# Rows turned once: attention stores them for the shared experts, and the routed experts share one block with the second half of the shared ones

**Profiler page.** How to read it: one execution, slowest core, us unless ns; L and a number is a source line. 1 busy time by engine, 2 the same in 40 slices (tenths; PEclk the granted TensorE clock), 3 DMA queues, 4 the chain that set the end, 5 groups by cost and what they waited for, 6 DMA issues and landing times. The chain is left out here.

```text
span 1473.4 us, 31692 instructions
## 1 busy us (share of the span) xinstructions
PE 1316.5 (89%) x10041; PEld 1111.7 (75%) x10044; DVE 709.3 (48%) x1504; ACT 723.8 (49%) x1290; POOL 719.6 (49%) x570
## 2 busy tenths in 40 slices
PE   4787888999999999968799799999999999969997
PEld 2676777878788888857677678888888877848886
DVE  3666767666666666646455522222222221216666
ACT  2565757777777776755345333333333333313332
POOL 1222534444445444534357476657564764224664
PEclk8898999999999999989999999999999999989998
DMA  6700020202020202052245455445444644233443
GB/s 211 240 2 1 16 80 16 79 14 78 14 78 17 75 21 71 21 133 68 88 134 170 145 208 170 163 152 185 145 160 140 210 143 150 82 96 101 143 143 114
DMA packets 97055, 157.69 MB, mean 107 GB/s; under 512 B 7512, under 2 KB 75096, under 8 KB 96864
## 3 DMA queue, kind: packets, MB, share of 16 engines
q1 hardware_dynamic: 61584, 98.91, 20.2%
q0 software_dynamic: 11008, 33.57, 7.1%
q10 hardware_dynamic: 24400, 24.39, 5.1%
HBM read 103.85 MB, written 52.99 MB: 106 GB/s over the span
## 5 line engine op out<-in xcount | busy, mean ns | idle before, releaser
L1842 POOL TENSOR_TENSOR w_hi<-raw,nought 128x1024 fp32r<-128x1024 f32 x62 | 117.4, 1894 | 153.5 <-DMA raw<-in_rw 143.1
L708 POOL TENSOR_SCALAR_AFFINE_SELECT A<-A 128x1536 f32<-128x1536 f32 x64 | 100.7, 1573 | 143.6 <-ACT A L642 143.5
L1982 DVE TENSOR_TENSOR r_prod<-r_U,r_act_g 128x512 f32<-128x512 f32 x84 | 58.1, 692 | 233.1 <-ACT r_act_g L1940 233.1
L1897 PE MATMUL r_D<-w_down,LG 128*128 x672 | 159.2, 380 | 1.7 <-ACT LG L1954 1.7
L1940 ACT ACTIVATE r_act_g<-r_G 128x512 f32<-128x512 f32 x84 | 50.2, 597 | 214.7 <-PE r_U L91 214.7
L1844 POOL TENSOR_TENSOR w_lo<-raw,w_hi 128x1024 fp32r<-128x1024 f32 x62 | 147.4, 2378 | 4.9
L1897 PEld LDWEIGHTS r_D<-w_down,LG 128*128 128x128 f32 x672 | 121.1, 190 | 15.3 <-issue 2.4
L688 POOL TENSOR_TENSOR qz<-qT,k_sums 128x512 f32<-128x512 f32 x33 | 42.1, 1275 | 133.0 <-DVE k_sums L769 133.0
L1277 POOL DMA_INDIRECT slot_rows<-f_sw_raw,slot_i x64 | 68.9, 1076 | 65.7 <-DVE slot_i L1390 32.8
L1976 DVE TENSOR_TENSOR x_lo<-r_X,x_hi 128x256 fp32r<-128x256 f32 x84 | 35.6, 424 | 124.0 <-ACT x_hi L1931 123.9
L642 ACT ACTIVATE A<-pS 128x1536 f32<-128x1536 f32 x64 | 92.2, 1441 | 0.0
(11 more groups left out here) (277 smaller groups left out, 3929.1 us busy)
## 6 DMA issues: line engine op xcount, KB each, us to landing
raw<-in_rw SPq DMA_DIRECT2D x64, 512.0 KB, 5.5
w_down<-in_rw SPq DMA_DIRECT2D x32, 512.0 KB, 3.8
slot_rows<-X SPq DMA_DIRECT2D x24, 512.0 KB, 5.9
r_rows<-slot_rows ACTq DMA_DIRECT2D x44, 256.0 KB, 2.9
slot_results<-LG ACTq DMA_DIRECT2D x42, 256.0 KB, 2.9
X<-in_x SPq DMA_DIRECT2D x8, 1024.0 KB, 12.2
f_sw_raw<-h_rows POOLq DMA_DIRECT2D x16, 512.0 KB, 4.4
out<-s_res SPq DMA_DIRECT2D x16, 512.0 KB, 3.1
```

The costliest lines, as they stand in the source:

```text
L708: pool.affine_select(out=a, in_=a, compare_op=ALU.is_ge, fill=0.0, base=0, pattern=[[0, 12], [1, P]], channel_multiplier=-1).then_inc(s["s ...
L1842: pool.tensor_tensor(w_hi[:, slot, w], raw[k][:, w], nought[:, :].broadcast_to([P, W3]), ALU.add).then_inc(w_lead, 1)
L1897: mm = pe.matmul(pD[:, 0:E], aT[k % 2][:, j, :], w_down[:, bass.ds(slot, 1), j * E:(j + 1) * E].rearrange("p a w -> p (a w)"), start=j == ...
```

**Old kernel.**

| what | value |
|---|---|
| median of 3 runs (lowest to highest) | 1474.88 us (1471.99 to 1475.6) |
| profiled execution: time, span | 1475.0 us, 1473.4 us |
| TensorE busy in the span, mean granted clock | 1316.5 us (89%), 0.961 |
| 10 to 645 us (attention): TensorE busy, clock | 555.61 us, 0.96 |
| 645 to 830 us (`shared_first`) | 157.38 us, 0.92 |
| 830 to 1305 us (`routed`) | 454.39 us, 0.98 |
| 1305 to 1318 us (seam) | 3.73 us, 0.74 |
| 1318 to 1459 us (`shared_last`) | 140.24 us, 0.99 |
| 1459 to 1474 us (end) | 5.12 us, 0.69 |
| first turn of `shared_first`, start and busy | 650.49 us, 1.97 us |
| first shared product of `shared_first`, start | 655.54 us |
| `split_by_expert` of 1,792 elements (ScalarE) | 8.46 us |
| copy of `h2T` in attention (ScalarE), x28 | from 167.5 to 634.1 us |
| 256 KB row loads and stores of `routed`, issue to landing | 2.9 us |

**Computes.**

```python
h = _layernorm(x, axis=-1) * (1 + ca) + sa
x = x + ga * _L0_attn_ref(h, W_qkv, W_out)
h = _layernorm(x, axis=-1) * (1 + cb) + sb
x = x + gb * _L0_ffn_ref(h, gate_w, shared..., routed...)
# _L0_ffn_ref, x of shape (8192, 256):
shared_out = _swiglu(x, shared_gate_w, shared_up_w, shared_down_w)   # inner width 512
logits = x @ gate_w
topk_ids, topk_val = argmax(logits), max(logits)
xs = x * sigmoid(topk_val)
routed_out = rows of xs, sorted by expert, through _swiglu of their expert, put back in order
return shared_out + routed_out
```

**Modification.** Attention's `h2T` is laid out by feature chunk and stored to a new DRAM tensor `h2_cols` after each copy; the last batch's is stored by `shared_first`. Both shared parts load these columns in place of rows, without turns, and split them out of SBUF. The turns' waits for `pT` are gone; placing waits for the pick before last. The copy that regroups `onehot` by expert writes its output in order and reads with a stride. `routed` and `shared_last` become one block, `experts`: the second shared half lies in buffers of the routed experts' weights, its first columns are loaded once all weights are split, its first two gate-and-up chunks stand in the last routed round, and the gathers wait for the last stores of results. `h2` itself is still stored for the scatter. The rest of the second shared half is as before under new names.

```diff
+    hT_d = nc.dram_tensor("h2_cols", [P, EC, N], F32).ap()
...
-            routed(nc, scope, locals())
-        with ExitStack() as scope:
-            shared_last(nc, scope, locals())
+            experts(nc, scope, locals())
...
-    h2T = sb("h2T", [P, 2, EC, P])
+    h2T = sb("h2T", [P, EC, 2 * P])
...
+                if not first and not last:
+                    for u in range(PB):
+                        wait(sp, "h2T_out", pairs(b - 1, u))
+                        sp.dma_start(hT_d[:, :, bass.ds(((b - 1) * TB + 2 * u) * P, 2 * P)],
+                                     h2T[:, :, :]).then_inc(h2T_stored, 16)
...
+            sp.wait_ge(h2T_stored, 16 * PB * (B - 1))
...
-                        mm = pe.transpose(pO[:, t * E + c * P:t * E + c * P + P], h2[u % 2][:, t, c * P:c * P + P], ident[:, :])
+                        mm = pe.transpose(pO[:, (c * 2 + t) * P:(c * 2 + t + 1) * P], h2[u % 2][:, t, c * P:c * P + P], ident[:, :])
...
-                        act.activation(h2T[:, :, :, :].rearrange("p t c l -> p (t c l)"), pO[:, :], ACT.Copy).then_inc(s["h2T_out"], 1)
+                        stored = (b - 1) * (16 * PB) + 16 * (i - 4)
+                        if not isinstance(stored, int) or stored > 0:
+                            act.wait_ge(h2T_stored, stored)
+                        act.activation(h2T[:, :, :].rearrange("p c l -> p (c l)"), pO[:, :], ACT.Copy).then_inc(s["h2T_out"], 1)
...
-    rows = [sb(f"rows{n}", [P, G, E]) for n in range(2)]
+    cols = [sb(f"cols{n}", [P, EC, G * P]) for n in range(2)]
...
             def load(k):
-                wait(sp, "turned", k - 1)
-                sp.dma_start(rows[k % 2][:, :, :], h2_t[:, k * G:(k + 1) * G, :]).then_inc(rows_in[k % 2], 16)
+                wait(sp, "hs_lo", k - 1)
+                sp.dma_start(cols[k % 2][:, :, :], hT_d[:, :, k * G * P:(k + 1) * G * P]).then_inc(cols_in[k % 2], 16)
+
+            def store(u):
+                wait(sp, "h2T_out", u + 1)
+                at = (T7 + 2 * u) * P
+                sp.dma_start(hT_d[:, :, at:at + 2 * P], h2T[u % 2][:, :, :]).then_inc(h2T_stored[u % 2], 16)
...
+            store(0)
+            store(1)
+            load(2)
+            store(2)
+            store(3)
+            for k in range(3, NG):
                 load(k)
+            for n in range(2):
+                sp.wait_ge(h2T_stored[n], 16 * PB // 2)
...
-            def turn(k):
-                pe.wait_ge(rows_in[k % 2], k // 2 * 16 + 16)
-                wait(pe, "hs_lo", k)
-                if k == 1:
-                    wait(pe, "h2T_out", 2)
-                    wait(pe, "chosen", 2)
-                if k == 2:
-                    wait(pe, "count_out", 1)
-                if k in (3, 4):
-                    wait(pe, "picked", 2 * k - 4)
-                for t in range(G):
-                    for c in range(EC):
-                        mm = pe.transpose(pT[:, c, t * P:t * P + P], rows[k % 2][:, t, c * P:c * P + P], ident[:, :])
-                mm.then_inc(s["turned"], 1)
...
             def place(q):
                 wait(pe, "bases_ready", 1)
+                wait(pe, "picked", q - 1)
...
             for k in range(NG + 1):
-                if k < NG:
-                    turn(k)
...
             def rows_lead(k):
-                wait(act, "turned", k + 1)
+                act.wait_ge(cols_in[k % 2], k // 2 * 16 + 16)
                 wait(act, "gu_done", chunks(k - 2, 3))
-                act.activation(h_hi[k % 2][:, :, :], pT[:, :, :], ACT.Copy).then_inc(s["hs_hi"], 1)
+                act.activation(h_hi[k % 2][:, :, :], cols[k % 2][:, :, :], ACT.Copy).then_inc(s["hs_hi"], 1)
...
             def h2T_copy(u):
                 wait(act, "h2_turned", u + 1)
                 wait(act, "lg_done", u - 1)
-                act.activation(h2T[u % 2][:, :, :, :].rearrange("p t c l -> p (t c l)"), pT[:, 0, :], ACT.Copy).then_inc(s["h2T_out"], 1)
+                if u >= 2:
+                    act.wait_ge(h2T_stored[u % 2], 16 * (u // 2))
+                act.activation(h2T[u % 2][:, :, :].rearrange("p c l -> p (c l)"), pT[:, 0, :], ACT.Copy).then_inc(s["h2T_out"], 1)
...
             def split_by_expert(n):
                 lo, hi = ((0, T7), (T7, NT))[n]
                 wait(act, "marked", (1, PB + 1)[n])
-                act.activation(by_expert[n][:, :].rearrange("p (x t) -> p t x", x=X), onehot[:, lo:hi, :], ACT.Copy).then_inc(s["split_out"], 1)
+                act.activation(by_expert[n][:, :].rearrange("p (x t) -> p x t", x=X), onehot[:, lo:hi, :].rearrange("p t x -> p x t"),
+                               ACT.Copy).then_inc(s["split_out"], 1)
...
+            norm2(0)
             for j in range(IC):
                 act.dma_start(dn(sw_raw, j), dn(sw_d, j)).then_inc(dn_in[j], 16)
-            norm2(0)
...
             def rows_rest(k):
                 wait(dve, "hs_hi", k + 1)
-                dve.tensor_tensor(h_lo[k % 2][:, :, :], pT[:, :, :], h_hi[k % 2][:, :, :], ALU.subtract).then_inc(s["hs_lo"], 1)
+                dve.tensor_tensor(h_lo[k % 2][:, :, :], cols[k % 2][:, :, :], h_hi[k % 2][:, :, :], ALU.subtract).then_inc(s["hs_lo"], 1)
...
-def shared_last(nc, scope, g):
-def routed(nc, scope, g):
+def experts(nc, scope, g):
...
+    pT, pY = (scope.enter_context(nc.psum_tensor(n, [P, 2, 512], F32)) for n in ("r_X_s_T", "r_AD_s_Y"))
+    pX = [pT[:, n, :] for n in range(2)]
+    pA, pD = pY[:, 0, :], pY[:, 1, :]
+    pY = pY[:, :, :].rearrange("p n (t e) -> p (n t) e", e=E)
+
+
+    def over(buf, n, e):
+
+        flat = buf[:, :, :].rearrange("p a w -> p (a w)") if len(buf.shape) == 3 else buf[:, :]
+        return flat[:, n * G * E:(n + 1) * G * E].rearrange("p (t e) -> p t e", e=e)
+
+    late_cols, got = [over(raw[0], n, G * P) for n in range(2)], [over(raw[1], n, E) for n in range(2)]
+    res, gated = [over(w_down, n, E) for n in range(2)], over(w_down, 2, E)
+    assert (X - 3) % SLOTS == SLOTS - 1
+    h_hi, h_lo = ([over(w_hi, 2 * SLOTS - 2 + m, G * P), over(w_lo, m, G * P)] for m in range(2))
+    a_hi, a_lo = ([over(w_lo, 4 + m, 512)[:, n, :] for n in range(2)] for m in range(2))
...
+            each_expert(sp, load)
+            sp.wait_ge(w_ready, 2 * X)
+            late_load(0, 0)
...
+            each_expert(pool, split, 1)
+            last_used = pool.value_load(rounds_i[0:1, 0:1], min_val=SURE - 1, max_val=STEPS - 1)
+            for h in range(U // 2):
+                pool.wait_ge(y_stored[h], last_used * 16 + 16)
+                apart(pool, noted, last_used)
+            for n in range(2):
+                group(0, n)
+            with pool.Fori(1, HB) as b:
+                for n in range(2):
+                    group(b, n)
...
+            def late_body(b, first, last):
+                for n in range(1 if last else 2):
+                    opened = first and n == 0
+                    if not first or n:
+                        late_gate_up(b, n - 1, 3)
+                        late_down(b, n - 1, 2)
+                    if not last and not opened:
+                        late_gate_up(b, n, 0)
+                    if not first or n:
+                        late_down(b, n - 1, 3)
+                    if not last:
+                        if not opened:
+                            late_gate_up(b, n, 1)
+                        late_down(b, n, 0)
+                        late_gate_up(b, n, 2)
+                        late_down(b, n, 1)
...
+                    if last and k < 2:
+                        late_gate_up(0, 0, k)
+                if last:
+                    wait(pe, "y_out", it * U)
             rounds(pe, body)
+            batches(pe, late_body)
...
+                    if last and k == 0:
+                        lead_rows(0, 0)
...
+                    if last and k == 1:
+                        silu(0, 0, 0)
+                        lead(0, 0, 0)
...
+            def lead_rows(b, n):
+                act.wait_ge(late_cols_in[n], b * 16 + 16)
+                late_wait(act, "gu_done", groups(b, n - 2, IC))
+                act.activation(h_hi[n][:, :, :], late_cols[n][:, :, :], ACT.Copy).then_inc(late["hs_hi"], 1)
...
+            batches(act, late_body)
...
+                    if last and k == 0:
+                        rest_rows(0, 0)
...
+            def rest_rows(b, n):
+                late_wait(dve, "hs_hi", groups(b, n))
+                dve.tensor_tensor(h_lo[n][:, :, :], late_cols[n][:, :, :], h_hi[n][:, :, :], ALU.subtract).then_inc(late["hs_lo"], 1)
...
+            batches(dve, late_body)
```

More of the change, by code:

```diff
@@ L520, in logits @@
                     for c in range(EC):
-                        mm = pe.matmul(pO[:, t * X:(t + 1) * X], h2T[:, t, c, :], gate[:, c, :], start=c == 0, stop=c == EC - 1)
+                        mm = pe.matmul(pO[:, t * X:(t + 1) * X], h2T[:, c, t * P:(t + 1) * P], gate[:, c, :], start=c == 0, stop=c == EC - 1)
                 mm.then_inc(s["lg_done"], 1)
@@ L913, in shared_first @@
     h2 = sb("h2", [P, TB, E])
```

(143 more changed lines are left out.)

218 lines of the change are left out of this document (44 added, 174 removed).

**Forecast.** The prediction took TensorE to bound the stretches that change (busy 140.24 of 141 us in the second shared half). Turns 11.2, first shared half 9 and seam 15, less 1 for attention, gave 34 us saved: 1441 us, range 1433 to 1452.

**Effect.** Run time went down by 1.1%.

The changed kernel takes 1458.18 us (median of 4 runs, 1457.12 to 1459.4), the kernel before in the same comparison 1475.19 us. The ratio is 0.9889, with a 95% interval of 0.9874 to 0.9904: faster by 17 us (1.1%), half of the 34 us that were forecast, and above the range. At a margin of 2% such a change counts as the same time, to which the prediction gave a chance of 0.03.

A forecast was written before the change was run, and what follows sets the result against it.

The forecast's parts named there:

- the turns: Both shared halves: 14 of 16 turns stand inside a full TensorE stream; removing them at 0.80 us each saves 11.2 us.
- the seam: From last routed to first shared product: 11.4 us between, some 3 of bubbles, about 1.5 of lower clock; net 15 us.
- the overlap with the draining round: Two gate-and-up chunks put into the draining last routed round remove some 3 us of drain bubbles.
- The first shared half: Weaker, later placing waits 4 us, shorter regrouping copy 3 us, no turn before the first product 2 us: together 9 us.
- The regrouping by expert: First shared half: ScalarE's 8.46 us copy, ahead of the one the logits await, gets shorter written in order; 3 us.
- counts and picks: First shared half: turns held TensorE 2.9 and 2.1 us until VectorE read the same PSUM; 4 us counted back.
- Attention: Added stores are small, each landing in about 3 us with a copy every 8; 0 gain, with 1 us of caution.
- the slower side: Attention's 28 copies each wait over 1.3 us for their stores, on the chain through the logits: 1480 us; chance 0.02.

**Why the prediction was wrong.**

The time fell by 17.0 us (1.1%, inside the margin of 2% that counts as the same) and not by 34. **The main cause of the measured outcome is that the turns were not on the chain that sets the pace where the groups of the shared halves follow one another.** Removing them took 0.80 us of work from TensorE at each group and gave nothing there: with 11 of them put back as dead work the kernel took 1458.46 us, against 1458.18 us without. What the change did gain, 17.9 us of the span, lies at the start and in the first groups of the first shared half and at the seam between the routed experts and the second. The seam was the other large miss: 8.7 us in place of 15.

**The step that failed first: "TensorE bounds the stretches that change: ... it is busy 140.24 of 141 us, so work taken from it there comes off the end", worth 11.2 us for 14 turns.** Measured for 11 of them, 0.3 us, which is inside the spread; the other three were not put back. The trace before held the answer. In the second half VectorE combines the early half of the output (2.45 us) ahead of the low split (the subtraction that makes the low part of the columns) that the next group's first product needs. In one of the groups that split ended at 1389.98 and the product began at 1390.04, and the product's weight load had waited 0.15 us for it; in all, six groups' weight loads waited 1.6 us for such splits. Engine and chain were level, and the busy share of one could not tell which of the two set the pace. With the turn away, the product waited 0.85 us for VectorE. With half of the gathers left out the five periods from group 2 to group 7 (each the time from one group's low split to the next) stayed, 90.42 us for 90.56; with the split and the last chunk moved ahead of the combining as well, they fell to 85.82 us, from 18.1 to 17.16 us each. With that order and all gathers the kernel took 1461.86 us, 3.7 us more than the change, since VectorE then waited 10.6 us for gathers. For the first half the prediction had no such busy share at all: there TensorE was busy for 157.38 of 185 us. ScalarE waits there for rows that it scales for the scatter, 22.7 us before and 22.6 us after. With the scaling left out, and these waits with it, three periods of its later groups fell from 57.75 to 50.16 us, and only then did a turn cost 0.89 us.

The Trainium skill, Perfetto Trace Analysis, section "Identifying the Most-Contended Engine", says that the matmul busy share is not a good measure of how close TensorE is to its limit, since pipelined matmuls look smaller in the trace, and it advises to look at the share of peak arithmetic and at the weight loads' busy share. By that rule 140 of 141 us is no proof of a bound; the trace agrees: weight loads were busy 121.19 of the same 141 us, and the groups ran 5% faster (17.16 us for 18.1) once the turns were gone, the gathers halved and VectorE's order changed.

**The seam, forecast 15 us: measured 8.7 us** (10.89 us up to the split of group 1, less 2.16 us ahead of the last round). The forecast took away the 11.4 us without a product between the last routed one and the first shared one, and they are gone. It failed in two steps. First, gathers: it said that their first sum was needed some 20 us later. It looked at the sum with the late half. The combining of the early half needs gathers too, and VectorE does it ahead of the split of group 1; VectorE waited 3.28 us for them and TensorE 4.09 us for the split. With half of the gathers left out that wait of TensorE fell to 1.48 us. So the overlap with the draining round, forecast at 3 us of bubbles and more, was worth little: with the opening chunks moved out of the last routed round the kernel took 1459.05 us, 0.9 us more and inside the spread, though its first late product started 10 us later. Second, no term stood for the entry to the last round: TensorE stood idle there for 4.59 us in place of 1.88 us. It stays at 4.89 us without the opening, so it comes with the single block, or with the code in it; what it is was not found. A further 1.56 us went in the period after group 1, and was not lost where the opening was moved out (17.97 us) or half of the gathers left out (17.96 us, for 19.53).

**The first shared half, forecast 9 us beside the turns: the sum came near, in part by luck.** The first product came 3.57 us earlier (forecast 2): 0.7 because attention ended earlier, 1.5 because the first load landed sooner after it, and 1.4 behind the landing, where the turn of 1.97 us had stood. Then 6.55 us more were gained up to group 4 (forecast 7, and 3.2 for the four turns there): 1.39 up to the split of group 1, 2.42 and 2.66 in the next two periods, 0.08 in the fourth. No run puts the turns of groups 1 to 3 back, so their share in it is not known. The regrouping by expert went from 8.46 to 3.33 us and the 4.9 us wait behind it vanished, but TensorE then waited 3.8 us for rows that GpSimd modulates. The waits for counts and picks, 2.9 and 2.1 us, are gone, while the wait for group 3's split grew from 5.35 to 8.8 us: ScalarE waits 8.5 us for a row load ahead of its part, as it did for 9.7 us before.

**Attention, forecast 0 with 1 us of caution: right.** Its last projection starts at 640.14 us (640.80 before) with 28 stores more, which landed 2.5 us (median) after their issue. The way in which the time was to end on the slower side, ScalarE's copies waiting for those stores, did not come about: none of the 28 copies shows such a wait.

The sum: 34.2 forecast, less 11.2 for the turns, less 6.3 for the seam, less 1.6 for the period behind it, and 2.7 more (1.0 of caution for attention that was not needed, 1.1 in the first half, 0.6 in the rest of it and at the end), come to 17.8, beside the 17.9 us between the spans.

**What to carry to other kernels.**

Before counting work taken from the busiest engine as time, look at the first instruction of the next step, its weight load included, and at what it needs. Here the other engine's result came 0.06 us before that start: two chains were level, and taking from one of them gave nothing. Test it cheaply in both directions: put the removed work back as dead work, and lighten the suspected chain. A chain freed may uncover a third of nearly the same length, as the gathers here, and then the right reordering makes the kernel slower (by 3.7 us here). Starting a stage early pays only if all that its second step needs comes early too.

**What the hardware showed that was not expected.**

- ScalarE's copy of 1,792 elements of 2 bytes took 8.46 us (4.7 ns an element) when it read in order and wrote with a stride of 56 elements, and 3.33 us (1.9 ns) when it wrote in order and read with a stride of 32. The Trainium skill, SBUF — State Buffer, section "Door 1: The DMA port swizzle", says that SBUF works in lines of 16 bytes and that 8 elements of bf16 can be strided over for free. Both strides here are beyond that, and both copies took longer for an element than attention's in-order copy of `h2T` (512 float32 elements in 0.59 us, 1.2 ns), so the trace agrees that striding costs. The strided write was 2.5 times as long as the strided read; whether that is the side or the longer stride is open, as no run changes one alone.
- In the changed kernel most of GpSimd's gathers follow each other at 1.44 us where they stand in straight code (1307.81, 1309.25, 1310.69) and at 2.0 us and more inside the loop (1354.25, 1356.39, 1358.38); between the copy of the indices and the gather it idles 0.27 us in the one and 0.81 us in the other. In the loop eight of them fill 17.5 of 18 us.
- The idle of TensorE ahead of the last routed round was 1.88 us with two blocks and 4.6 to 5.3 us in every kernel with one. After it, TensorE ran its products 0.43 us apart in place of 0.23 until 1290.48, as it had done for a shorter time before the change; the granted clock was 0.50 from 1286 to 1290 us, the lower of the two levels (1.2 GHz), and 1.00 from 1293 to 1300. Left open: no run isolates the cause of the idle.
